# First attention with one product of query and key weights; cross-attention masks turned straight into place; projection by tile

## The chip, the cores and the metric

The kernel runs on one core of one Trainium2 chip. The metric is the device time of one execution in microseconds (us); lower is better. Kernels are compared by the median of several executions. One further execution, taken by the hardware profiler, gives the trace. TensorE multiplies matrices into PSUM, VectorE (DVE), ScalarE (ACT) and GpSimd (POOL) work element by element, and SyncE (SP) issues nearly all the transfers (DMAs).

## The reference

One decoder layer on 2048 tokens of width 256, in float32:

```
# 1: causal self attention, one head of 256, no output projection
q = x @ Wq.T;  k = x @ Wk.T;  v = x @ Wv.T            # x: layer-normed tokens
x = x0 + softmax(causal(q @ k.T) / 16) @ v
# 2: cross attention, 16 heads of 16, over 1601 context tokens
logits = (qh @ kh.T) / 4 + mask * -1e9                # mask: [2048, 1601], an input
x = x + softmax(logits) @ vh @ Wo + bo
# 3: block: layer norm, causal self attention with 16 heads, then
#    a layer of 16 experts (1024 wide), two for each token; residuals
```

The first attention's scores are `x Wq^T Wk x^T`: the two projections enter them only through the product of the two weights. The wrapper adds a layer norm ahead of each part.

## The kernel before, in words

The program is written engine by engine: each engine runs its own list, and semaphores order the lists against each other. It has the stages A (first attention), B (cross attention), C (the block's attention) and the experts.

**Ahead of stage A.** TensorE transposes the three weights Wq, Wk, Wv (L1673 to L1678, twelve transposes of 128x128 into three PSUM banks), and VectorE copies each bank to `wT` (L1768). TensorE then transposes the normed tokens to `xnT` (`pe_turn`, L320), and VectorE copies those (`dve_turn`, L329). With `xnT` it makes the queries and keys (L1682 to L1689): sixteen groups of two matmuls with 512 columns, on four PSUM banks in turn, a query group and a key group alternately. ScalarE empties the query groups into `qT` (scaled by -1/16), VectorE the key groups into `kT` (L1777). The values follow (`pe_values`, L349), and then the score loop (`attention_a_pe`), whose scores are `qT` against `kT`. When the values are done, SP and GpSimd also begin to scale the cross attention's mask, tile by tile, into a DRAM tensor `mask2` (`sync_scale`, `pool_scale`); that runs beside stage A.

**Stage B** runs through 4 query blocks of 512 queries; each has 4 head groups of 4 heads, and each group 13 steps, one for 128 keys (`slot` in the code, 208 in all). A step has the scores with queries in the rows, for the row minima of the next group (`score`, L641; VectorE adds the mask and takes the minimum, L825), the scores with keys in the rows (`chunk`, L667), two heads of which VectorE adds the turned mask to (L848) and two GpSimd (L974), the exponentials (ScalarE, L778) and the products with the values (L693). The order inside a step is written out by hand in `steps`.

Everything that isn't a `chunk` or `values` goes through a ring of two score buffers of two PSUM banks each: `y_claim` makes TensorE wait until the buffer used two items earlier is free, `y_taken` makes the engine that empties it wait until it is full. All engines count the same order of items.

The mask for the `chunk` scores has to stand with keys in the rows: 13 tiles of 128x512 for each query block (`mask_turned(kt)`). TensorE transposes a tile (`turn`, L649), which SP has loaded from `mask2` to a stage of two places (`load_stage`, L1051). For the first query block ScalarE copies the tile straight into its place (L752). For the other three the tile goes another way: there is a turn in every third step from step 13 on (`turn_in`), ScalarE copies to a staging tile that lies in `causal` (`turned_stage`, L749), SP writes that to the DRAM tensor `mask2T` (L1063), and reads it back into its place (L1074) when the last head group of the query block before has used the old tile.

When a query block's four groups are done, its heads are normalised (`heads`, VectorE, L859 and L863), transposed (`headsT`) and projected (`project`): eight matmuls fill one score buffer with four tiles of 128x256 (L735), VectorE adds all four to the residual in one instruction (L876) and takes layer-norm statistics (L881, L884). Two steps later `norm` normalises them.

At step 28, SP also issues a zero fill of two DRAM tensors for the experts (L1085, L1087), and three weights.

Of the kernel before, what the change touches and what calls it, by code (L numbers as in the profile page):

```python
# [19 lines left out]
F32 = mybir.dt.float32  # L20
# [52 lines left out]
def decoder_program(nc, a):  # L73
    ctx = ExitStack()
    with ctx:
# [27 lines left out]
        half_neg = sb("half_neg", [P, NT])  # L103
# [8 lines left out]
        kT = probsT_mem[:, 2 * NT * P:4 * NT * P].rearrange("p (a t) -> p a t", a=2)  # L112
# [15 lines left out]
        stat6 = xnT[:, 0, 1808:1808 + 6 * NT].rearrange("p (t s) -> p t s", s=6)  # L128
        meanvar = xnT[:, 0, 1904:1904 + 2 * NT].rearrange("p (t s) -> p t s", s=2)
# [41 lines left out]
        qa_mm, qa_q, qa_k = sem("qa_mm"), sem("qa_q"), sem("qa_k")  # L171
# [20 lines left out]
        mask2T = nc.dram_tensor("mask2T", [KC * (NQB - 1), P, QB], F32).ap()  # L192
# [107 lines left out]
        def pool_rstd(pool, n, last):  # L300
# [7 lines left out]
            pool.tensor_tensor(rstd[:, :], rstd[:, :], half_neg[:, :], ALU.pow).then_inc(ln.rstd, 1)  # L308
# [78 lines left out]
        class HeadsStage:  # L387

            def __init__(self, name, causal_keys):
# [4 lines left out]
                self.parts = 2 if causal_keys else 3  # L394
                self.y_num = {"score": 1, "turn": 1, "shifts": GH // self.unit_banks, "heads": 1,
                              "headsT": 2 // self.unit_banks, "project": 2 // self.unit_banks, "first_pair": 1}
# [8 lines left out]
                self.y_free = [sem(f"{name}_y_free{n}") for n in range(3 if causal_keys else 2)]  # L405
# [7 lines left out]
                if self.masked:  # L413
# [3 lines left out]
                    self.turned_out = sem(name + "_turned_out")  # L417
                    self.turned_in = [sem(f"{name}_turned_in{n}") for n in range(2)]
# [80 lines left out]
            def steps(self, slot):  # L499
# [21 lines left out]
                for kind, late in (("headsT", 1), ("project", 2), ("norm", 4)):  # L521
                    n = self.finished(slot, at + late)
                    if n is not None and n % NG == NG - 1:
                        yield kind, n

            def program(self):
# [15 lines left out]
                yield self.chunks, "project", last  # L542
# [57 lines left out]
        turned_stage = causal[:, BANK:3 * BANK].bitcast(F32)  # L600

        def mask_here(eng, n, kt):


            j = KC * (BLOCKS[n][0] - 1) + kt
            if j < 0:
                wait_freed(eng, B, "turn", kt)
            else:
# [1208 lines left out]
```

## Time and profile before

| | |
|---|---|
| median of 3 runs | 2121.42 us (2118.93 to 2121.65) |
| the profiled execution's own time | 2121.39 us |
| its span, first to last instruction | 2119.6 us |
| TensorE busy | 1744.9 us, 82% |
| VectorE busy | 1396.8 us, 66% |
| ScalarE busy | 1156.7 us, 55% |
| GpSimd busy | 776.5 us, 37% |
| moved by DMA | 220.36 MB, 104 GB/s |

The shares are means over the whole span; the stages differ in what limits them. The span begins with the first instruction and ends with the last; the execution's time holds a little more around it.

### The profile page before, as it was taken

Reading aid. Unit: us, or ns where it says so; the run is one execution under the profiler, and the core shown is the slowest. Engines: PE = TensorE matmul, PEld = TensorE weight load, DVE = VectorE, ACT = ScalarE, POOL = GpSimd, SP = SyncE. Lnnn points to the kernel's source line nnn. Section 1 sums busy time; section 2 is a strip of 40 time slices with the busy share of each in tenths; the row PEclk is TensorE's granted clock in tenths of the full one; section 3 lists DMA queues with packets and bytes.
Section 4 is the critical chain, followed back from the end, with each engine's and each line's share of the span. In section 5 each row is a group of like instructions: output and inputs, shape, how many; then the busy total and the mean of one; then the engine's idle time right before and its main releaser. Section 6 shows DMA issues by size and latency. Waiting matters only on the chain. (4 is left out here: it accounts for less than half of the span.)

```text
span 2119.6 us, 28434 instructions
## 1 busy us (share of the span) xinstructions
PE 1744.9 (82%) x9640; PEld 827.9 (39%) x9640; DVE 1396.8 (66%) x2926; ACT 1156.7 (55%) x1596; POOL 776.5 (37%) x518
## 2 busy tenths in 40 slices
PE   6889878885888888888888578999999996099994
PEld 4556622221232223222222344433333324078883
DVE  5233278894989998999998657888898843211113
ACT  2221124884878887888788235656656672022221
POOL 3056142663656665667664251111011000501110
PEclk9999967997999999999999889999999997599997
DMA  5966134457534363324220052111000002135554
GB/s 160 106 232 227 71 119 113 117 138 210 175 104 121 108 186 105 98 79 150 71 71 1 16 159 72 36 36 31 23 27 19 1 1 86 51 115 199 202 168 154
DMA packets 156134, 220.36 MB, mean 104 GB/s; under 512 B 16747, under 2 KB 118516, under 8 KB 156002
## 3 DMA queue, kind: packets, MB, share of 16 engines
q1 hardware_dynamic: 152930, 213.31, 34.4%
q0 software_dynamic: 3072, 5.40, 0.7%
q8 instruction: 70, 1.15, 0.2%
q14 instruction: 62, 0.51, 0.1%
HBM read 167.58 MB, written 53.76 MB: 104 GB/s over the span
## 5 line engine op out<-in xcount | busy, mean ns | idle before, releaser
L825 DVE CUSTOM_DVE_ANT_0 pS<-pS,k_mem 128x800 f32<-128x800 f32 (+1 forms) x512 | 499.8, 1007 | 88.6 <-PE pS L641 65.9
L778 ACT ACTIVATE probsT_mem<-probsT_mem 128x1024 f32<-128x1024 f32 (+1 forms) x416 | 435.8, 1051 | 10.6 <-DVE probsT_mem L848 7.8
L693 PE MATMUL pV<-probsT_mem,v_aug 128*17 128x512 f32 (+4 forms) x2944 | 369.2, 573 | 2.0 <-ACT probsT_mem L778 1.8
L641 PE MATMUL pS<-k_mem,qm_mem 115*128 115x512 bf16 (+2 forms) x1024 | 277.8, 355 | 108.2 <-DVE xnT L825 72.9
L767 ACT ACTIVATE probsT_mem<-pS 128x1024 f32<-128x1024 f32 (+3 forms) x320 | 273.1, 896 | 151.0 <-PE pS L667 80.5
L974 POOL TENSOR_TENSOR probsT_mem<-probsT_mem,x_mem 128x1024 f32<-128x1024 f32 x120 | 283.7, 2364 | 149.9 <-ACT probsT_mem L765 142.6
L765 ACT ACTIVATE probsT_mem<-pM 128x512 f32<-128x512 f32 (+1 forms) x390 | 232.3, 596 | 90.3 <-PE pM L667 77.5
L974 POOL TENSOR_TENSOR probsT_mem<-probsT_mem,xnT 128x1024 f32<-128x1024 f32 (+1 forms) x75 | 177.2, 2362 | 127.1 <-ACT probsT_mem L765 122.1
L641 PEld LDWEIGHTS pS<-k_mem,qm_mem 115*128 115x128 bf16 x1024 | 67.5, 99 | 376.2 <-DVE xnT L825 221.2
L828 DVE TENSOR_REDUCE x_mem<-pT 128x1 f32<-128x512 f32 x253 | 166.1, 682 | 23.2 <-PE pT L641 22.8
L667 PE MATMUL pS<-qm_mem,k_mem 115*128 115x512 bf16 (+3 forms) x640 | 176.7, 349 | 2.6 <-ACT probsT_mem L767 1.1
L848 DVE TENSOR_TENSOR probsT_mem<-pT,x_mem 128x1024 f32<-128x1024 f32 x128 | 155.9, 1218 | 0.0
L641 PE MATMUL pT<-k_mem,qm_mem 115*128 115x512 bf16 (+3 forms) x424 | 144.1, 356 | 14.2 <-DMA qm_mem<-fq_parts 6.6
L667 PE MATMUL pM<-qm_mem,k_mem 115*128 115x512 bf16 (+1 forms) x390 | 149.2, 382 | 4.3 <-ACT probsT_mem L765 3.0
L667 PE MATMUL pT<-qm_mem,k_mem 115*128 115x512 bf16 (+1 forms) x416 | 125.2, 383 | 5.8 <-DVE probsT_mem L848 4.9
L988 POOL CAST x_mem<-x_mem 128x16 bf16<-128x16 f32 x16 | 3.5, 220 | 319.8 <-PE pT L641 133.1
L1395 PE MATMUL pS<-probsT_mem,k_mem 128*128 128x256 f32 x512 | 115.2, 384 | 1.2 <-DVE probsT_mem L1442 1.2
L1361 POOL DMA_INDIRECT y_rows<-probsT_mem,qm_mem x32 | 31.1, 972 | 209.5 <-DVE probsT_mem L1533 204.6
L1430 ACT ACTIVATE probsT_mem<-pS,qm_mem 128x256 f32<-128x256 f32 x128 | 52.8, 471 | 99.4 <-PE pS L1395 99.3
L1395 PEld LDWEIGHTS pS<-probsT_mem,k_mem 128*128 128x128 f32 x512 | 98.6, 193 | 15.4 <-issue 1.6
L934 POOL TENSOR_SCALAR k_mem<-k_mem 128x1601 f32<-128x1601 f32 x16 | 68.2, 4260 | 95.7 <-DMA k_mem<-in_mask_1x1xSxS_fk 95.5
L825 DVE CUSTOM_DVE_ANT_0 pT<-pT,causal 128x128 f32<-128x128 f32 (+3 forms) x171 | 83.6, 510 | 26.5 <-PE pT L641 26.1
(226 smaller groups left out, 2552.5 us busy)
## 6 DMA issues: line engine op xcount, KB each, us to landing
k_mem<-in_L_ffn_fc_w SPq DMA_DIRECT2D x32, 1024.0 KB, 7.7
k_mem<-mask SPq DMA_DIRECT2D x64, 400.5 KB, 3.2
k_mem<-mask SPq DMA_DIRECT2D x64, 400.0 KB, 3.3
k_mem<-in_mask_1x1xSxS_fk SPq DMA_DIRECT2D x16, 800.5 KB, 4.5
mask<-k_mem SPq DMA_DIRECT2D x16, 800.5 KB, 4.0
xnT<-mask SPq DMA_DIRECT2D x48, 256.0 KB, 3.5
mask2T<-causal SPq DMA_DIRECT2D x36, 256.0 KB
qm_mem<-cq_parts SPq DMA_DIRECT2D x112, 64.0 KB, 3.1
```

What stands on the lines that cost most here:

```text
L641: mm = pe.matmul(y_bank(st, k)[:, at:end], st.q[0:CROWS, n % 3, r, tq * P:(tq + 1) * P], st.keys[0:CROWS, GH * g + r, start + at:start + e ...
L667: mm = pe.matmul(out[0:rows, 0:QB - off], st.keys[0:CROWS, GH * g + r, kt * P:kt * P + rows], st.q[0:CROWS, n % 3, r, off:QB], start=True, ...
L693: mm = pe.matmul(pV[r * OW:r * OW + VW, off:QB], v_aug[0:rows, kt, GH * g + r, :], st.probs_of[0:rows, what % 4, r, off:QB], start=kt == 0 ...
L765: act.activation(out, scores, ACT.Copy).then_inc(st.copied, 1)
L767: act.activation(out, scores, ACT.Exp, scale=-1.0).then_inc(st.probs, 1)
L778: act.activation(out, out, ACT.Exp, scale=-1.0).then_inc(st.probs, 1)
L825: dve.tensor_tensor_reduce(scores, scores, mask, 1.0, FAR, ALU.add, ALU.min, out)\
L828: dve.tensor_reduce(out, scores, AX.X, ALU.min).then_inc(st.y_free[k % st.units], 1)
L848: ins = dve.tensor_tensor(st.probs_of[0:rows, slot % 4, pair, :], scores[0:rows, :, :], mask_turned(kt)[0:rows, :].unsqueeze(1).to_broadca ...
L934: pool.tensor_scalar(mask_rows[t % 2], mask_rows[t % 2], NEG_SCALE, None, ALU.mult)\
L974: pool.tensor_tensor(sums, sums, mask_turned(kt)[0:rows, :].unsqueeze(1).to_broadcast([rows, 2, QB]), ALU.add).then_inc(st.pool_added, 1)
L1395: mm = pe.matmul(pS[:, q, f % 2 * CAP:(f % 2 + 1) * CAP], w1_sb[:, j, b, f * P:(f + 1) * P], slot_xT[:, j, b, :], start=b == 0, stop=b == 1)
```

## The change

- The product `Wq^T Wk` is made once, by four matmuls straight from the raw weights; only Wv is still transposed. The queries are made with the product (eight groups, all emptied by ScalarE), and stage A's scores take `xnT` itself in the place of `kT`.
- The layer-norm statistics move out of `xnT` to a tile of their own, as `xnT` now lives through stage A; the constant -0.5 becomes one column.
- A mask tile for a later query block is turned three steps after the last head group of the query block before has used its place, one in each step, and ScalarE copies it straight into that place. `mask2T` and `turned_stage` go.
- In stage B the projection is cut into four items, one for a tile, in four successive steps, each with a score buffer of its own. Stage C's two pieces stay as they were. `norm` comes three steps later in stage B.

```diff
-        half_neg = sb("half_neg", [P, NT])
+        half_neg = sb("half_neg", [P, 1])
-        kT = probsT_mem[:, 2 * NT * P:4 * NT * P].rearrange("p (a t) -> p a t", a=2)
-        stat6 = xnT[:, 0, 1808:1808 + 6 * NT].rearrange("p (t s) -> p t s", s=6)
+        stats = sb("stats", [P, 8 * NT])
+        stat6 = stats[:, 0:6 * NT].rearrange("p (t s) -> p t s", s=6)
...
+                self.pieces_of = [(t, 1) for t in range(TQ)] if self.masked else [(0, 2), (2, 2)]
...
             def turn_in(self, slot):
                 if self.masked and slot < KC - 2:
                     return slot + 2
-                if self.masked and slot >= KC and slot % 3 == 1 and (slot - KC) // 3 < KC * (NQB - 1):
-                    return KC + (slot - KC) // 3
+                n, kt = self.chunk(max(slot - 3, 0))
+                if self.masked and slot >= 3 and BLOCKS[n][1] == NG - 1 and BLOCKS[n][0] < NQB - 1:
+                    return KC * (BLOCKS[n][0] + 1) + kt
...
-                for kind, late in (("headsT", 1), ("project", 2), ("norm", 4)):
+                steps = [("headsT", 1, None), ("norm", 7 if self.masked else 4, None)]
+                steps += [("project", 2 + p if self.masked else 2, p) for p in range(len(self.pieces_of))]
...
                 if kind == "project":
-                    wait_freed(pe, st, "headsT", what)
-                    for tq in range(TQ):
-                        at = tq % (2 * st.unit_banks) * D
-                        if at == 0:
-                            k = y_claim(pe, st, y)
+                    n, p = what
+                    wait_freed(pe, st, "headsT", n)
+                    k = y_claim(pe, st, y)
+                    first, tiles = st.pieces_of[p]
+                    for j in range(tiles):
+                        at = (first + j) * P
                         for b in range(2):
-                            mm = pe.matmul(y_bank(st, k)[:, at:at + D], st.headsT[:, b, tq * P:(tq + 1) * P],
+                            mm = pe.matmul(y_bank(st, k)[:, j * D:(j + 1) * D], st.headsT[:, b, at:at + P],
                                            w_sb[:, 3, b, :], start=b == 0, stop=b == 1)
...
                     if what >= KC:
-                        if what > KC:
-                            act.wait_ge(st.turned_out, 16 * (what - KC))
-                        out = turned_stage
+                        last = st.first[NG * (what // KC) - 1] + kt
+                        act.wait_ge(st.dve_added, last + 1)
+                        act.wait_ge(st.pool_added, last + 1)
...
-                        sp.dma_start(mask2T[turned - KC, 0:rows, :], turned_stage[0:rows, :])\
-                          .then_inc(st.turned_out, 16)
...
-                        sp.dma_start(mask_turned(kt)[0:rows, :], mask2T[j, 0:rows, :]).then_inc(st.turned_in[j % 2], 16)
...
-                    mm = pe.matmul(pS[:, n, 0:w], qT[:, b, t * P:(t + 1) * P], kT[:, b, c:c + w],
+                    mm = pe.matmul(pS[:, n, 0:w], qT[:, b, t * P:(t + 1) * P], xnT[:, b, c:c + w],
...
-            for w in range(3):
-                for h in range(2):
-                    for b in range(2):
-                        mm = pe.transpose(pS[:, w, b * D + h * P:b * D + (h + 1) * P],
-                                          w_raw[:, w, h, b * P:(b + 1) * P], ident[:, :])
-                mm.then_inc(wT_done, 1)
-            pe.wait_ge(wT_ready, 3)
+            for b in range(2):
+                for o in range(2):
+                    mm = pe.matmul(pS[:, 0, b * D:(b + 1) * D], w_raw[:, 0, o, b * P:(b + 1) * P], w_raw[:, 1, o, :],
+                                   start=o == 0, stop=o == 1)
+            mm.then_inc(wT_done, 1)
+            for h in range(2):
+                for b in range(2):
+                    mm = pe.transpose(pS[:, 1, b * D + h * P:b * D + (h + 1) * P], w_raw[:, 2, h, b * P:(b + 1) * P],
+                                      ident[:, :])
+            mm.then_inc(wT_done, 1)
+            pe.wait_ge(wT_ready, 2)
             pe_turn(pe, 0, 0, xn)
             pe.wait_ge(xT_ready, 8)
-            for i in range(16):
-                w, h, c = i % 2, i // 2 % 2, i // 4
+            for i in range(8):
+                h, c = i % 2, i // 2
...
-            for j in range(8):
-                h, c = j % 2, j // 2
-                dve.wait_ge(qa_mm, 2 * j + 2)
-                dve.tensor_copy(kT[:, h, c * BANK:(c + 1) * BANK], pS[:, (2 * j + 1) % 4, :]).then_inc(qa_k, 1)
```

## Rows read from the trace of the kernel before

**Rows 1.** Busy time of each engine by stretch, granted TensorE clock, DMA share

```profile
53.00:106.00 53.00, 47.25 (x164) 29.54 (x164) 13.84 (x22) 10.92 (x24) 0.88 (x1) 0.97 0.99 106
...
901.00:954.00 53.00, 45.21 (x267) 13.15 (x264) 51.41 (x91) 46.97 (x64) 37.20 (x20) 1.00 0.28 79
```

**Rows 2.** Timeline of TensorE, 48 to 262: start, us, operation, count, idle before

```profile
49.15 1.47 PE L1676 MATMUL pS<-ident,k_mem 128*128 128x128 f32 x12
56.19 5.02 PE L320 MATMUL pS<-ident,x_mem 128*128 128x128 f32 x32 [5.57 <-DVE k_mem L1770]
62.79 27.73 PE L1687 MATMUL pS<-xnT,k_mem 128*128 128x512 f32 x64 [1.58 <-DVE xnT L329]
90.36 13.98 PE L349 MATMUL pT<-k_mem,xnT 128*128 128x256 f32 x64
...
253.40 7.20 PE L1153 MATMUL pM<-h_mem,probsT_mem 128*128 128x257 f32 x32 [0.83 <-ACT probsT_mem L1173]
```

**Rows 3.** Timeline of VectorE, 49 to 57, and its last normalisations in finer cut

```profile
49.70 4.65 DVE L297 TENSOR_SCALAR x_mem<-x_sb,xnT,rstd 128x256 f32<-128x256 f32 x10
...
52.28 2.06 DVE L297 TENSOR_SCALAR x_mem<-x_sb,xnT,rstd 128x256 f32<-128x256 f32 x2
...
54.27 1.87 DVE L1770 COPY k_mem<-pS 128x512 f32<-128x512 f32 x3
```

**Rows 4.** Timeline of GpSimd, 30 to 60

```profile
50.75 3.13 POOL L919 MEMSET k_mem<- 3x1601 bf16 x1 [10.44 <-PE pS L1676]
```

**Rows 5.** Timeline of ScalarE, 60 to 70

```profile
64.81 0.60 ACT L1726 ACTIVATE qm_mem<-pS 128x512 f32<-128x512 f32 x1 [29.62 <-PE pS L1687]
```

**Rows 6.** Timeline of SP's queue at the end of the mask scaling

```profile
221.22 1.74 SPq L1045 DMA_DIRECT2D k_mem<-mask  x4
```

**Rows 7.** Timeline of VectorE, mask additions in head groups 1 and 14

```profile
349.25 1.22 DVE L848 TENSOR_TENSOR probsT_mem<-pT,x_mem 128x1024 f32<-128x1024 f32 x1
...
352.96 1.22 DVE L848 TENSOR_TENSOR probsT_mem<-pT,x_mem 128x1024 f32<-128x1024 f32 x1
...
1049.89 1.22 DVE L848 TENSOR_TENSOR probsT_mem<-pT,x_mem 128x1024 f32<-128x1024 f32 x1
...
1052.88 1.22 DVE L848 TENSOR_TENSOR probsT_mem<-pT,x_mem 128x1024 f32<-128x1024 f32 x1
```

**Rows 8.** Timeline of TensorE at the first query block's projection

```profile
602.12 3.69 PE L735 MATMUL pS<-w_sb,h_mem 128*128 128x256 f32 x16 [0.76 <-DVE xnT L825]
```

**Rows 9.** Timeline of VectorE, heads and projection of the first query block

```profile
594.27 0.26 DVE L859 RECIPROCAL rsum<-pS 128x16 f32<-128x16 f32 x1
...
595.01 1.00 DVE L825 CUSTOM_DVE_ANT_0 pS<-pS,k_mem 128x800 f32<-128x800 f32 x1
...
605.91 1.23 DVE L876 TENSOR_TENSOR x_sb<-pS,x_sb 128x1024 f32<-128x1024 f32 x1 [3.00 <-PE pS L735]
...
608.77 0.98 DVE L825 CUSTOM_DVE_ANT_0 pS<-pS,k_mem 128x801 f32<-128x801 f32 x1
```

**Rows 10.** Timeline of SP's queue around the zero fill

```profile
464.84 0.51 SPq L1063 DMA_DIRECT2D mask2T<-causal  x1
465.69 0.67 SPq L1085 DMA_DIRECT2D slots_in<-k_mem  x1
...
496.22 1.19 SPq L1045 DMA_DIRECT2D k_mem<-mask  x2
```

**Rows 11.** Waits, 440 to 560: who waited for whom, us, times, longest

```profile
ACT causal L753 <- DMA mask2T<-causal: 22.8, 1, 22.8
```

**Rows 12.** Timeline of VectorE at the end of the stall

```profile
503.25 1.00 DVE L825 CUSTOM_DVE_ANT_0 pS<-pS,k_mem 128x801 f32<-128x801 f32 x1 [19.49 <-DMA k_mem<-mask]
...
507.27 1.00 DVE L825 CUSTOM_DVE_ANT_0 pS<-pS,k_mem 128x801 f32<-128x801 f32 x1 [1.88 <-PE pS L641]
```

**Rows 13.** Timeline of VectorE at the last projection

```profile
1183.38 1.22 DVE L876 TENSOR_TENSOR x_sb<-pS,x_sb 128x1024 f32<-128x1024 f32 x1 [6.02 <-PE pS L735]
```

**Rows 14.** DMA issues of the page: KB each, median us to landing

```profile
xnT<-mask SPq DMA_DIRECT2D x48, 256.0 KB, 3.5
```

More of the change, by code:

```diff
@@ L404, in __init__ @@
                 self.y_full = sem(name + "_y_full")
-                self.y_free = [sem(f"{name}_y_free{n}") for n in range(3 if causal_keys else 2)]
+                self.y_free = [sem(f"{name}_y_free{n}") for n in range(3)]
                 self.min_ready = sem(name + "_min_ready")
@@ L520, in steps @@
                     yield "heads", self.finished(slot, at)
-                for kind, late in (("headsT", 1), ("project", 2), ("norm", 4)):
+                steps = [("headsT", 1, None), ("norm", 7 if self.masked else 4, None)]
+                steps += [("project", 2 + p if self.masked else 2, p) for p in range(len(self.pieces_of))]
+                for kind, late, p in steps:
                     n = self.finished(slot, at + late)
                     if n is not None and n % NG == NG - 1:
-                        yield kind, n
+                        yield kind, n if p is None else (n, p)
             def program(self):
@@ L541, in program @@
                 yield self.chunks, "headsT", last
-                yield self.chunks, "project", last
+                for p in range(len(self.pieces_of)):
+                    yield self.chunks, "project", (last, p)
             def last_item(self, item):
@@ L598, in wait_item @@
                 eng.wait_ge(st.y_free[k % st.units], k // st.units + 1)
-        turned_stage = causal[:, BANK:3 * BANK].bitcast(F32)
         def mask_here(eng, n, kt):
[L605 to L608, printed above, removed]
-                eng.wait_ge(B.turned_in[j % 2], 16 * (j // 2 + 1))
+            wait_freed(eng, B, "turn", KC * BLOCKS[n][0] + kt)
         def mask_turned(kt):
@@ L872, in heads_dve @@
                         dve.wait_ge(bias_added, 1 if st.masked else 2)
-                    tiles = 2 * st.unit_banks
-                    for t in range(TQ * done, TQ * (done + 1), tiles):
-                        k = y_taken(dve, st, y)
-                        dve.tensor_tensor(resid[:, t:t + tiles, :],
-                                          y_bank(st, k).rearrange("p (t d) -> p t d", d=D),
-                                          resid[:, t:t + tiles, :], ALU.add).then_inc(st.y_free[k % st.units], 1)
-                    wait_freed(dve, st, "project", what)
+                    n, p = what
+                    first, tiles = st.pieces_of[p]
+                    t = TQ * done + first
+                    k = y_taken(dve, st, y)
+                    dve.tensor_tensor(resid[:, t:t + tiles, :],
+                                      y_bank(st, k)[:, 0:tiles * D].rearrange("p (t d) -> p t d", d=D),
+                                      resid[:, t:t + tiles, :], ALU.add).then_inc(st.y_free[k % st.units], 1)
+                    if p < len(st.pieces_of) - 1:
+                        continue
+                    for m in range(len(st.pieces_of)):
+                        wait_freed(dve, st, "project", (n, m))
                     for t in range(TQ * done, TQ * done + TQ):
@@ L1006, in heads_pool @@
                         cleared += 1
-                if kind == "project":
+                if kind == "project" and what[1] == len(st.pieces_of) - 1:
                     t = TQ * done
@@ L1013, in heads_pool @@
                     if st.causal_keys:
-                        wait_freed(pool, st, "project", what)
+                        for m in range(len(st.pieces_of)):
+                            wait_freed(pool, st, "project", (what[0], m))
                         pool.tensor_tensor(x_sb[:, t:t + TQ, :], x_sb[:, t:t + TQ, :], h_sb[:, t:t + TQ, :], ALU.add)\
@@ L1570, in _ @@
             sp.wait_ge(val_ready, KC + NT)
-            sp.wait_ge(qa_mm, 16)
+            sp.wait_ge(qa_mm, 8)
             sync_scale(sp)
@@ L1767, in _ @@
             dve_norm(dve, 0, x_sb, xn, val_range["c"])
-            for w in range(3):
-                dve.wait_ge(wT_done, w + 1)
-                dve.tensor_copy(wT[:, w, :, :].rearrange("p b o -> p (b o)"), pS[:, w, :]).then_inc(wT_ready, 1)
+            for n, w in enumerate((0, 2)):
+                dve.wait_ge(wT_done, n + 1)
+                dve.tensor_copy(wT[:, w, :, :].rearrange("p b o -> p (b o)"), pS[:, n, :]).then_inc(wT_ready, 1)
             dve.wait_ge(val_mm, KC)
```

52 lines of the change are left out of this document (15 added, 37 removed).

## The prediction

> **What bounds the kernel now.** I read the busy time by stretch first, then the timelines of the engines in the two stretches that the diff touches, then the waits. Two stretches matter, and they have different limits.
>
> Ahead of the first attention, TensorE sets the pace. In the second fortieth of the span it is the only engine that is nearly full, at a granted clock of 0.97, which is 2.4 GHz for almost all of the stretch [rows 1]. Its timeline shows why: the 32 matmuls of the queries and keys (L1687, 64 records) fill 27.73 us without a gap of note, the value projection follows at once, and the score loop behind it [rows 2]. Ahead of the 27.73 us stands a gap of 5.57 us in which TensorE waits for VectorE's copies of the transposed weights [rows 2, 3].
>
> In the cross attention VectorE sets the pace: 51.41 of 53 us in an undisturbed stretch [rows 1]. Each step costs it two or three row minima and one mask addition. So what TensorE or ScalarE does there is free, unless it holds one of the two score buffers (a pair of PSUM banks each) that VectorE is fed through. The masks' turning does hold one: with a turn in every step the first step takes 352.96 - 349.25 = 3.71 us, without turns 1052.88 - 1049.89 = 2.99, so a turn costs 0.72 us of the path [rows 7]. The projection holds one longer: TensorE computes four tiles into one buffer for 3.69 us [rows 8], VectorE idles 3.00, then adds and takes statistics from 605.91 to 608.77, 2.86 us. Together 5.86 [rows 9], at three query blocks' ends in the loop. And once there is a stall of 19.49 us [rows 12], while SP's queue carries 8.2 MB of zero fill (4096 rows of 257 and of 256 floats, from the shapes) [rows 10].
>
> **The change, part by part.** The sum is made against the profiled execution's 2121.39 us, which is 1.8 above its span of 2119.6 and 0.03 below the median of the three runs.
>
> *Product of the weights.* Of the 32 matmuls 16 stay: 27.73 / 2 = 13.87 us leave, at the same clock. They are on the path, since nothing else is as long there: ScalarE alone now empties the buffers, at 0.60 us a group [rows 5] against 27.73 / 16 = 1.73 of TensorE, with four buffers. The VectorE copies that go (L1777) lay in TensorE's shade and are worth nothing. The product itself is four matmuls of 256 columns, 13.98 / 32 = 0.437 each by the value projection's row [rows 2], 1.75 us, in place of eight of twelve transposes (8 / 12 of 1.47 = 0.98). The 0.77 more lies inside the 5.57 us gap and costs nothing; with that cover gone it would cost 0.77. VectorE makes two weight copies in place of three: 1.87 / 3 = 0.62 off the path, because TensorE's next transposes wait for the last copy. Front: -14.5.
>
> One term is uncertain there. The signal that frees GpSimd's memset (L919, 50.75 to 53.88) comes behind the transposes [rows 4]. Of VectorE's ten normalisations beside it the first eight took 52.28 - 49.70 = 2.58 us, 0.32 each, the last two 2.06, which is 1.4 too long [rows 3]. The signal now comes 0.77 later. If the memset then misses the normalisations, 1.4 us more are gained, 15.9 in all; if it holds VectorE through its whole length, to 53.88 + 0.77 = 54.65, four normalisations follow that and the copies start at about 55.9 in place of 54.27, so that 12.8 are left. I keep the delay as it stands, between the two. The Trainium skill (SBUF — State Buffer, "Who interferes with whom") has it that VectorE in a two-port mode and GpSimd exclude each other for a whole instruction, whoever issues first. By that rule it would be the 12.8; the trace agrees in part only, since normalisations still ran at 0.32 from 50.75 to 52.28, inside the memset's row.
>
> *The mask scaling behind it.* It starts when the value projection ends and so moves 14.5 us forward, into the key loads, with the transfers 0.99 busy [rows 1]. Even if it ended no earlier, the first loads of scaled rows, which wait for all of it, are issued at 221.22 [rows 6], and the attention would then end at about 253.40 + 7.20 - 14.5 = 246.1 [rows 2]. That is 25 us of cover. Without it the front's gain would shrink by as much as is missing.
>
> *Mask tiles straight into place.* The 39 turns stay, with TensorE's transposes and ScalarE's copy. Before, one stood in every third step, from step 13 on; now thirteen stand in a row, from the fourth step of the last head group of a query block to the third step of the next group. 3 and 13 have no common factor, so each position of a group got a turn three times before, and gets it three times now. 39 x 0.72 = 28 us stay as they are: 0, by an estimate of plus or minus 2. That a turn in every step costs no more than a single one is what the first group shows [rows 7]. ScalarE's new waits are for additions three steps back, and its own exponentials have waited for those already. On SP 39 writes and 39 reads of 256 KB go, with their waits; one stage load per step is issued in the crowded stretches, as in the first group.
>
> *The stall.* SP issues a turned tile's write at 464.84, after waiting for ScalarE's copy, and the fill from 465.69 [rows 10]. The mask rows that VectorE needs are issued at 496.22 behind it and used at 503.25 [rows 10, 12]. They remain behind the fill. What goes is, first, a stage load and a tile's write ahead of the fill: 0.5 MB, at 8.2 MB in the 30.5 us from 465.69 to 496.22 about 1.9 us (an estimate); second, SP's 0.85 us between the two; third, ScalarE's wait of 22.8 us for the second tile's write [rows 11], which kept a buffer after the rows had come, so that VectorE idled 1.88 us once more, ahead of 507.27 [rows 12]. Between 0 (another wait takes the place) and 1.9 + 0.85 + 1.88 = 4.6; I take -3.5, near the far end, as all three causes disappear. The Trainium skill (DMA: Bandwidth & Descriptors, "Queues, rings and completion order") states that on each DMA engine the descriptors of one ring are consumed in order. By that rule the rows can't pass the fill, and ScalarE's 22.8 us must not be read as a gain of 22.8; the trace agrees, with 7 us from issue to use at the fill's tail.
>
> *Projection by tile.* Each tile now takes a buffer of its own at the end of four successive steps. Per tile: at least VectorE's add, 1.23 / 4 = 0.31; at most TensorE's 3.69 / 4 = 0.92 uncovered plus the add, 1.23. The nearest rows are the heads' step, where a buffer is used the same way and VectorE's detour is 595.01 - 594.27 = 0.74 with no idle time [rows 9], and the turn's 0.72. I take 0.72. With the statistics, 2.86 - 1.23 = 1.63, a boundary costs 4 x 0.72 + 1.63 = 4.51 against 5.86: -1.35, three times -4.1. Bounds: -8.9 (0.31 each) and +2.2 (1.23 each). The normalisation moves three steps later, at the same price. After the last step all four tiles follow each other; the add behind the last shrinks from 1.22 to about 0.31 [rows 13]: -0.9, between that and 0.
>
> The statistics in a tile of their own, the one-column exponent and the second attention's two pieces change no count of instructions: 0.
>
> Sum: -14.5 - 3.5 - 4.1 - 0.9 = -23.0, and 2121.4 - 23.0 = 2098.4, said as 2098.
>
> **Rivals.** *Only the front gains.* The tiles cost 1.23 and the stall keeps its length: 2121.4 - 14.5 + 2.2 = 2109. For it: VectorE has no slack, so each extra buffer is felt [rows 1]. Against: the heads' detour with no idle [rows 9]. *All terms at their good ends:* 2121.4 - 15.9 - 4.6 - 8.9 - 0.9 = 2091. *The whole stall goes*, as ScalarE's wait would suggest: some 16 more, 2082. Against it: VectorE itself waits for the rows, not for the tile [rows 12]. *The gain is eaten* by the mask scaling or a lower clock: 2112 to 2121; 25 us of cover stand against it.
>
> *Slower: the crowded turns starve.* A tile's stage load is issued only after the turn two before it, by an SP that also waits for VectorE's row minima. If it lands late, TensorE stands at the turn, ahead of the scores queued behind it, and VectorE starves. From 23.0 / 39 = 0.6 us a turn this eats everything; at 1.5 us a turn, 2098 + 58 = 2156. Against it: such a load lands 3.5 us after its issue in the median [rows 14], with two steps to go, and the first group, with a load in every step, keeps to 3.71 us [rows 7].
>
> **How the numbers follow.** Forecast 0.60, with 2093 to 2104 as its own range; only the front 0.18; all good ends 0.12; whole stall 0.03; gain eaten 0.03; starved turns 0.04. About 0.2%, or 4 us, is what a measurement of this kernel can tell from no change. Faster by more: 0.60 + 0.18 + 0.12 + 0.03 + 0.01 = 0.94; within 0.02; slower 0.04. The range 2089 to 2110 takes in both neighbouring cases.
>
> **What would show it.** Right: the matmuls at the front fill about 13.9 us and the attention's first scores start about 14.5 earlier; the step lengths with turns stay at 3.71 in the crowded stretches; the four steps with tiles are each about 0.7 longer, the last by 1.6 more; the stall ends within 2 us of the mask rows' landing. Wrong: idle time of TensorE ahead of the turns on a stage load, VectorE idle about 1 us ahead of each tile's add, the mask scaling's end behind the attention's, or a low clock through the shortened front.

## The result and the profile after

The changed kernel takes 2103.26 us in the median of four runs (2100.42 to 2103.36), the kernel before 2120.65 us beside it. The ratio is 0.9914, with a 95% interval of 0.9899 to 0.9928. The forecast was 2098 (2089 to 2110). The profiled execution took 2103.36 us with a span of 2101.6, against 2121.39 and 2119.6, so 18.0 us have to be found between the two traces. 23.0 were forecast. All executions of all runs count as one state, but for one of the masks alone, which took 4091.13 us and is left out of its ratio.

**The front.** The timeline of TensorE in the changed kernel (start, us, operation, count, idle before) answers to [rows 2]:

```profile
49.43 1.89 PE L1656 MATMUL pS<-k_mem 128*128 128x256 f32 x8
...
55.89 5.20 PE L319 MATMUL pS<-ident,x_mem 128*128 128x128 f32 x32 [4.13 <-DVE k_mem L1754]
62.52 14.00 PE L1672 MATMUL pS<-xnT,k_mem 128*128 128x512 f32 x32 [1.43 <-DVE xnT L328]
76.36 13.98 PE L348 MATMUL pT<-k_mem,xnT 128*128 128x256 f32 x64
...
239.24 7.20 PE L1132 MATMUL pM<-h_mem,probsT_mem 128*128 128x257 f32 x32 [0.83 <-ACT probsT_mem L1152]
```

27.73 us have become 14.00, the weight product of 1.89 lies in the gap ahead, and the attention's last product starts at 239.24 in place of 253.40: 14.16 us. ScalarE, at 0.60 a group, now waits 1.12 between groups, so TensorE kept the pace. VectorE's and GpSimd's timelines there answer to [rows 3, 4]:

```profile
49.97 4.67 DVE L296 TENSOR_SCALAR x_mem<-x_sb,stats,rstd 128x256 f32<-128x256 f32 x10
54.56 1.27 DVE L1754 COPY k_mem<-pS 128x512 f32<-128x512 f32 x2
```

```profile
51.88 1.97 POOL L916 MEMSET k_mem<- 3x1601 bf16 x1 [11.09 <-PE pS L1661]
```

The memset's row starts 1.13 later and is 1.16 shorter, so it ends where it ended, at 53.85 in place of 53.88; the ten normalisations take 4.67 in place of 4.65 us.

**The stall.** SP's queue (the length is that of the issue, in which the queue stands) and VectorE behind it, answering to [rows 10, 12]:

```profile
443.36 0.68 SPq L1064 DMA_DIRECT2D slots_in<-k_mem  x1
444.09 12.11 SPq L1066 DMA_DIRECT2D y_rows<-k_mem  x1
456.24 16.17 SPq L1070 DMA_DIRECT2D w_sb<-in_L_ffn_k_w  x1
...
473.87 22.51 SPq L1043 DMA_DIRECT2D k_mem<-mask  x6
```

```profile
481.51 1.00 DVE L818 CUSTOM_DVE_ANT_0 pS<-pS,k_mem 128x801 f32<-128x801 f32 x1 [19.38 <-DMA k_mem<-mask]
...
483.56 0.99 DVE L818 CUSTOM_DVE_ANT_0 pS<-pS,k_mem 128x801 f32<-128x801 f32 x1
...
487.83 1.00 DVE L818 CUSTOM_DVE_ANT_0 pS<-pS,k_mem 128x801 f32<-128x801 f32 x1 [1.19 <-PE pS L635]
```

From the fill's issue to that of the mask rows it is still 30.5 us, and VectorE is idle for 19.38 in place of 19.49. What changed is the stretch behind: ScalarE's wait for a turned tile is gone, and the five steps after the stall, from one mask addition to the next, take 2.99, 5.00, 5.42, 3.14 and 3.94 us in place of 5.91, 5.19, 6.42, 4.31 and 3.94. The runs told of below bear this out. With the old masks (three profiles) the stall's step takes 22.47 to 23.55 us and the five behind it 23.7 to 25.8 together; with the new masks and the fill in one piece (seven profiles) 21.97 to 23.43 and 19.6 to 20.5.

**Projection by tile.** TensorE and VectorE at the first two tiles of the first query block, answering to [rows 8, 9]; the last rows are the fourth tile and the statistics:

```profile
580.40 1.10 PE L730 MATMUL pS<-w_sb,h_mem 128*128 128x256 f32 x4 [0.76 <-DVE xnT L818]
...
584.13 1.03 PE L730 MATMUL pS<-w_sb,h_mem 128*128 128x256 f32 x4
```

```profile
581.61 0.42 DVE L870 TENSOR_TENSOR x_sb<-pS,x_sb 128x256 f32<-128x256 f32 x1 [0.41 <-PE pS L730]
582.10 1.00 DVE L818 CUSTOM_DVE_ANT_0 pS<-pS,k_mem 128x801 f32<-128x801 f32 x1
...
585.36 0.42 DVE L870 TENSOR_TENSOR x_sb<-pS,x_sb 128x256 f32<-128x256 f32 x1
586.11 1.00 DVE L818 CUSTOM_DVE_ANT_0 pS<-pS,k_mem 128x800 f32<-128x800 f32 x1 [0.34 <-PE pS L635]
...
594.22 0.42 DVE L870 TENSOR_TENSOR x_sb<-pS,x_sb 128x256 f32<-128x256 f32 x1
594.78 1.41 DVE L878 BATCH_NORM_STATS2 stats<-x_sb 128x6 f32<-128x256 f32 x4
```

VectorE idles ahead of the addition or ahead of the next score minimum. Between mask additions these four steps take 4.95, 4.01, 5.05 and 5.19 us; without a tile they take 3.94, 2.99, 3.94 and 2.99. So a boundary costs 1.01 + 1.02 + 1.11 + 2.20 = 5.34 us, against 5.86 before.

**The end of the cross attention and behind it.** Here the sum lost. TensorE's last projection takes 5.21 us in place of 3.72, and VectorE's additions follow it, in the place of the one of [rows 13]:

```profile
1160.54 0.42 DVE L870 TENSOR_TENSOR x_sb<-pS,x_sb 128x256 f32<-128x256 f32 x1 [5.25 <-PE pS L730]
1161.95 0.42 DVE L870 TENSOR_TENSOR x_sb<-pS,x_sb 128x256 f32<-128x256 f32 x1 [0.99 <-PE pS L730]
1162.82 0.43 DVE L870 TENSOR_TENSOR x_sb<-pS,x_sb 128x256 f32<-128x256 f32 x1 [0.44 <-PE pS L730]
1163.68 0.42 DVE L870 TENSOR_TENSOR x_sb<-pS,x_sb 128x256 f32<-128x256 f32 x1 [0.44 <-PE pS L730]
```

The reason is the clock. The windows of TensorE (stretch, its length, busy time and count, granted clock, DMA share, GB/s) of the changed kernel and of the kernel before, at the same place of the program:

```profile
1148.00:1152.00 4.00, 2.32 (x18) 1.00 0.01 4
1152.00:1156.00 4.00, 2.36 (x15) 0.83 0.00 0
1156.00:1160.00 4.00, 2.89 (x11) 0.50 0.00 0
1160.00:1164.00 4.00, 3.64 (x14) 0.81 0.00 0
```

```profile
1170.10:1174.10 4.00, 2.28 (x18) 1.00 0.00 0
1174.10:1178.10 4.00, 2.39 (x18) 1.00 0.00 0
1178.10:1182.10 4.00, 2.89 (x15) 1.00 0.00 0
1182.10:1186.10 4.00, 1.25 (x6) 1.00 0.27 91
```

Before the clock fell, TensorE's work was alike in both: 18 matmuls and 2.3 of 4 us busy in the first window. But in the execution after, the granted clock was at 0.50, which is 1.2 GHz, when the last projection began, and in the one before at 1.00, which is 2.4 GHz, until the projection had ended. The way from the last mask addition to the projection, with the last heads in it, also grew, from 8.75 to 9.62 us.

How far each profiled execution is ahead of the profile of before, at the same instruction, in us (the runs to the right are told of below):

| point | changed | again | front alone | masks alone | projection whole | tiles alone |
|---|---|---|---|---|---|---|
| end of the first attention | 14.2 | 14.8 | 13.5 | -0.8 | 14.2 | -0.9 |
| first scores of the cross attention | 16.3 | 16.9 | 15.5 | 1.3 | 16.0 | 1.3 |
| its head group 4 | 22.4 | 24.9 | 17.4 | 9.4 | 23.6 | 3.3 |
| its head group 14 | 22.1 | 23.3 | 16.1 | 2.4 | 20.8 | 6.7 |
| behind its last projection | 20.4 | 21.4 | 12.4 | 2.6 | 18.1 | 2.9 |
| end of the span | 18.0 | 21.1 | 12.1 | 2.1 | 16.1 | 1.6 |

(Groups 4 and 14 are not alike in turns: before, those of a block were spread over all its groups, now they stand at its end, so the column of the masks reads high at group 4.)

### The profile page after: what moved, and what is told of

The parts are those of the page before. It is cut to its first block and busy times, and to the rows that moved or that the text cites. A ratio compares the mean times of both kernels' runs of the same rounds, so it can differ in the third digit from the quotient of the medians.

```text
span 2101.6 us, 28244 instructions
## 1 busy us (share of the span) xinstructions
PE 1732.8 (82%) x9608; PEld 823.0 (39%) x9608; DVE 1396.3 (66%) x2929; ACT 1156.4 (55%) x1596; POOL 774.7 (37%) x518
## 5 line engine op out<-in xcount | busy, mean ns | idle before, releaser
L821 DVE TENSOR_REDUCE x_mem<-pT 128x1 f32<-128x512 f32 x253 | 166.2, 683 | 23.1 <-PE pT L635 22.7
L635 PE MATMUL pT<-k_mem,qm_mem 115*128 115x512 bf16 (+3 forms) x424 | 144.1, 356 | 14.8 <-DMA qm_mem<-fq_parts 6.9
```

The source lines that it names most:

```text
L635: mm = pe.matmul(y_bank(st, k)[:, at:end], st.q[0:CROWS, n % 3, r, tq * P:(tq + 1) * P], st.keys[0:CROWS, GH * g + r, start + at:start + e ...
L821: dve.tensor_reduce(out, scores, AX.X, ALU.min).then_inc(st.y_free[k % st.units], 1)
```

## The experiments

**The same kernel again.**

> The changed kernel once more, on the chip of the next three runs, as their reference. Both theories: 2103.3 us, 17.4 us under the kernel before on the same chip, within 1.5 us. It also tells what a second profiled execution of the same instructions gives for the stretches whose clock differed between the two profiles: the query split of 14.0 us at 1.00 of the clock, and the last projection of stage B, 5.2 us where the kernel before took 3.7. If these two come out otherwise here, they are properties of one execution and not of the change.

It took 2101.31 us beside 2123.82, ratio 0.9900 (0.9885 to 0.9914). The query split is as fast as in the first profile after, 14.00 us, and so it is in every later run, those without the front's edit too; the last projection is slow again. But the two profiles of the same instructions are 3.1 us apart: 1.4 of it in the step of the stall (22.01 us here, 23.43 there), 1.2 at the start of the experts. So no single profile tells differences below 3 us, and steps must be compared where no stall lies between.

**The first part alone.** The edit is the front's part of the diff; masks and projection stay.

```
-            for i in range(16):
-                w, h, c = i % 2, i // 2 % 2, i // 4
+            for i in range(8):
+                h, c = i % 2, i // 2
...
```

> The kernel before with the first part of the change alone: product of the two weights, the normalised tokens as keys, statistics in a buffer of their own. Masks and projection are as before. Theory as predicted: 14.5 us less than before, 2106.1 us. Theory from the two traces: 14.2 us in the front, and some 2 us more where the query split of the second attention runs at a higher clock, so 16.3 us less, 2104.4 us. Rival: the front's gain alone makes up the whole difference of the changed kernel, 17.4 us, 2103.3 us, and the other two parts cancel.

Measured: 2106.46, ratio 0.9916 (0.9904 to 0.9929), by the ratio 17.8 us less (15.1 to 20.4). 16.3 and 17.4 lie inside, 14.5 just outside. The profile shows where: 13.5 us at the end of the first attention (14.2 and 14.8 in the two of the changed kernel), and then 2 more at the query split. But the next run, which has the old front, is 2 us ahead there too. The windows of TensorE over the split, first in the kernel before, then with the masks alone:

```profile
272.00:276.00 4.00, 2.88 (x16) 0.74 0.00 0
276.00:280.00 4.00, 3.53 (x4) 0.50 0.00 0
280.00:284.00 4.00, 4.00 (x10) 0.90 0.00 0
```

```profile
272.00:276.00 4.00, 2.42 (x16) 1.00 0.00 0
276.00:280.00 4.00, 2.76 (x7) 1.00 0.00 0
280.00:284.00 4.00, 4.00 (x11) 1.00 0.02 8
```

So the 2 us belong to the one profiled execution of before, not to the change. The profiled execution of this run was its slowest of five, 2109.24; it loses 3.7 us from group 14 to behind the last projection, where its clock fell to 0.50.

**The second part alone.**

```
-                    act.activation(out[0:rows, :], y_bank(st, k)[0:rows, 0:QB], ACT.Copy)\
+                    act.activation(mask_turned(kt)[0:rows, :], y_bank(st, k)[0:rows, 0:QB], ACT.Copy)\
...
-                        sp.dma_start(mask_turned(kt)[0:rows, :], mask2T[j, 0:rows, :]).then_inc(st.turned_in[j % 2], 16)
```

> The kernel before with the second part alone: the turned mask tiles are written straight to their place, the turns spread over the steps, and no row copies through memory. Theory as predicted: 3.5 us less, 2117.2 us, the turns free and the stall shorter by 1.9 us of transfers and 0.85 us of queue time. Theory from the two traces: the stall itself (VectorE 19.4 us idle behind the zero fill) keeps its length to 0.3 us; the steps behind it give 4.1 us and the turns in crowded steps take 1.5 us back, so 2.6 us less, 2118.0 us. Rival: the turns starve the crowded steps, slower by over 4 us.

The edit is that of the changed kernel, with the turns thirteen in a row, not spread as the expectation has it. Measured: 2123.03 beside 2123.82, ratio 0.9999 (0.9990 to 1.0008): between 2.1 us less and 1.7 more. That excludes the predicted 3.5 as the part's net worth, and the theory from the traces, 2.6, by a little. Its steps say part of why. The stall's step is 21.97 us with the new masks and 22.47 in the run with the old ones, and the five behind it 19.6 against 24.6. So the part gains some 4 us there once the two turns that left those steps are taken off (1.44). But the thirteen turns in a row (their steps are the crowded ones) cost 9.3 us at each of three block borders, 28.0 in all, where the spread ones had cost 26.5. And two dips of the clock, in its groups 0 and 9 (0.78 to 0.88 of it granted over the steps they lengthen), add 1.5 and 2.0 us. Still this profiled execution, 2119.26, was the fastest of the run; what held the median 3.8 us above it the profile can't show and stays open.

**The third part undone.**

```
-                self.pieces_of = [(t, 1) for t in range(TQ)] if self.masked else [(0, 2), (2, 2)]
+                self.pieces_of = [(0, TQ)] if self.masked else [(0, 2), (2, 2)]
```

> The changed kernel with one thing undone: stage B projects a finished query block whole, four tiles and their residual addition in one step, as before; norm stays at its new step. Theory as predicted: the tile form is worth 1.35 us at each of three block borders and 0.9 us at the end, so this is 5.0 us slower than the changed kernel, 2108.3 us. Theory from the two traces: the four tiles cost about 1.0 us each and not 0.72, so the tile form is worth 0.55 us at each border, 1.7 us in all, and loses about as much at the end of the stage, where four small additions follow one another: within 1.7 us of the changed kernel, 2103 to 2105 us.

Measured: 2105.21, ratio 0.9917, against 2101.31 for the changed kernel on the same chip: 3.9 us, between the two expectations, with the two intervals (0.9904 to 0.9930 and 0.9885 to 0.9914) overlapping. In the profiles groups 4, 8 and 12, which hold the borders, take 58.44, 58.41 and 55.52 us against 58.01, 58.09 and 54.95: 1.3 us in all for the tiles. At the end, with the clock low in both, the whole form gives back 2.7 us and the tiles 1.9, some 0.8 for the tiles. The rest of the 3.9 the profiles do not show.

**The third part alone.**

```
-                self.y_num = {..., "project": 2 // self.unit_banks, ...}
+                self.y_num = {..., "project": 1, ...}   # with pieces_of and its users
```

> The kernel before with the third part alone: projection of a finished query block by tile, with norm at its new step. Theory as predicted: 4.1 us at the three borders and 0.9 us at the end, 5.0 us less than before. Theory from the run with the whole projection: 0.4 to 1.1 us at a border, 2 us in all, and 1.3 us at the end, 3 us less than before. Rival: without the crowded turns of the new mask part the tiles fall into other steps, and the gain goes: within 1 us of the kernel before.

Measured: 2120.25 beside 2121.39, ratio 0.9991 (0.9982 to 0.9999): by the ratio 0.2 to 3.8 us less. The predicted 5.0 is outside, the 3 from the other run inside. From its first scores to group 14 it gets 5.4 us further ahead. But 1.6 of it is a step of group 4 in which the kernel before ran at 0.73 of the clock, and 2.1 are the steps behind the stall, which the tiles do not touch; that leaves 1.7. At the last projection it loses 3.8, with the clock at 0.50.

**What a tile costs: half the product.**

```
-                        for b in range(2):
+                        for b in range(1 if st.masked else 2):
...
```

This kernel leaves out the second of the two products of each tile, so its result lacks half of the heads.

> The changed kernel with half of the projection of the second attention left out: of the two products that make a tile's sum only the first is made (its output lacks the other half of the heads). Everything else, VectorE's addition too, stands. Theory: what the tile adds to a step is VectorE's wait for TensorE, so a product of about 0.5 us less shortens each of the twelve tiles by about 0.4 to 0.5 us, 5 to 6 us in all. Rival: the price is VectorE's own addition, the bank and the handing over, so the steps keep 4.95, 4.01, 5.05 and 5.19 us and only the end of the stage, where four tiles follow one another, gets shorter by up to 2 us.

The steps took 4.66, 3.85, 4.77 and 5.09 us. TensorE's time on the tile fell from 1.03-1.10 to 0.60-0.67 us, and the price of the first three tiles from 1.01, 1.02 and 1.11 to 0.72, 0.86 and 0.83. VectorE no longer idles ahead of its addition. That is neither theory in full: 0.16 to 0.29 us less a tile, not 0.4 to 0.5. What it shows is that a tile with 0.60-0.67 us of TensorE costs what a turn costs, whose four transposes take TensorE 0.60-0.63 us and which VectorE never reads (4.66, 3.85 and 4.77 us at the same places of a group in the crowded steps). The price goes with how long TensorE is busy filling a score buffer, and hardly with who empties it. Whether VectorE then waits for the buffer or for the scores that TensorE does later, these runs do not separate. The median, 2098.18, is 3 us under the changed kernel's, but the intervals overlap (0.9875 to 0.9913 here, 0.9885 to 0.9914 there).

**The same tile elsewhere in its step.** All four moved behind the product of the VectorE-masked heads, so that the mask addition (1.22 us, 1.14 to the next start) runs beside them.

```
                 yield "chunk", 1
+                for p in range(len(self.pieces_of) if self.masked else 0):
+                    n = self.finished(slot, 5 + p)
+                    if n is not None and n % NG == NG - 1:
+                        yield "project", (n, p)
...
-                steps += [("project", 2 + p if self.masked else 2, p) for p in range(len(self.pieces_of))]
+                if not self.masked:
+                    steps += [("project", 2, p) for p in range(len(self.pieces_of))]
```

> The changed kernel with the four projection tiles of a block moved inside their step: from its end to the place behind the product of the VectorE-masked heads, so that VectorE's mask addition of 1.14 us runs while TensorE projects. Theory: the tile costs 1.0 us and not the 0.72 predicted since VectorE, which sets the step, waits 0.41 us for TensorE's product and then 0.2 to 0.3 us for the next score behind it; with the addition ahead of it the tile costs its own 0.42 us and a little: 0.5 us a tile, so 12 tiles give 6 us, with the changed kernel at 2101 to 2103.3 us this comes to 2095 to 2097 us. Rival: the price of a tile is that it holds a bank of the double-buffered scores, which no place in the step mends: within 1 us of the changed kernel.

Measured: 2105.68, ratio 0.9931 (0.9913 to 0.9949): no gain, rather a loss. The tiles in the steps of 3.94 us did as hoped (4.35 and 4.34, so 0.41 and 0.40 for a tile, VectorE's own addition), the one in the step of 2.99 between them did not (4.10). But the step in which the shift values are made grew from 7.90, 7.90 and 5.42 us to 10.30, 9.56 and 7.39. The timelines of VectorE and GpSimd there:

```profile
603.77 1.00 DVE L823 CUSTOM_DVE_ANT_0 pS<-pS,k_mem 128x800 f32<-128x800 f32 x1 [3.69 <-PE pS L640]
```

```profile
592.96 0.24 POOL L1022 TENSOR_SCALAR rstd<-stats 128x4 f32<-128x4 f32 x1 [3.70 <-DVE stats L886]
...
594.49 2.35 POOL L976 TENSOR_TENSOR probsT_mem<-probsT_mem,xnT 128x1024 f32<-128x1024 f32 x1 [0.17 <-POOL rstd L1025]
597.09 2.37 POOL L976 TENSOR_TENSOR probsT_mem<-probsT_mem,xnT 128x1024 f32<-128x1024 f32 x1 [0.26 <-DVE xnT L831]
599.59 0.22 POOL L990 CAST xnT<-xnT 128x16 bf16<-128x16 f32 x1
```

GpSimd takes the deviations with the last tile. That now stands ahead of its own mask addition of the same step, so GpSimd waits 3.70 us for the statistics, runs its additions late, and splits the shift values 2.8 us after VectorE has made them (596.80), where it was 1.1 (599.54 to 600.66). TensorE gets them late, and VectorE waits 3.69.

**The same for the turns.**

```
-                if self.turn_in(slot) is not None:
-                    yield "turn", self.turn_in(slot)
...
                 yield "chunk", 1
+                if self.turn_in(slot) is not None:
+                    yield "turn", self.turn_in(slot)
```

> The changed kernel with the turn of a mask tile moved inside its step: behind the product of the VectorE-masked heads instead of ahead of it. Theory: a turn costs 0.72 us at its old place since its four transposes stand ahead of the product for which VectorE waits; behind it they run under VectorE's addition of 1.14 us, and 50 turns lose most of their 0.72 us: 15 to 35 us less, 2068 to 2088 us. Rival: TensorE is near its own limit in these steps (each of its columns counts wherever it stands) or the bank that a turn holds delays the next scores: within 4 us of the changed kernel.

Measured: 2088.11, ratio 0.9846 (0.9829 to 0.9863). The crowded steps read 3.62, 4.27 and 3.52 us where they had been 3.85, 4.77 and 3.71, so thirteen turns cost 6.1 us in place of 9.3. The gain between the profiled executions is 12.9 us (2100.26 to 2087.34), short of the expected 15 to 35: a turn keeps 0.47 us of its 0.72. The timeline of TensorE and of VectorE in this run:

```profile
519.64 0.63 PE L643 MATMUL pS<-ident,xnT 128*128 128x128 f32 x4 [0.25 <-DVE xnT L818]
```

```profile
520.30 1.22 DVE L841 TENSOR_TENSOR probsT_mem<-pT,x_mem 128x1024 f32<-128x1024 f32 x1
...
522.06 1.00 DVE L818 CUSTOM_DVE_ANT_0 pS<-pS,k_mem 128x800 f32<-128x800 f32 x1 [0.54 <-PE pS L635]
```

The addition runs straight behind the minimum now, but the score that follows still comes 0.54 late.

**The fill in pieces.**

```
-                if kind == "values" and what == 2 * KC:
+                if kind == "values" and 2 * KC <= what <= 2 * KC + SLOTS // P:
...
+                        sp.dma_start(slots_in.rearrange("(p s) d -> p s d", p=P)[:, i:i + 1, :],
+                                     empty_slot.unsqueeze(1)).then_inc(zero_out, 16)
...
```

The second buffer is cut in the same way, and the three weights' loads move behind the last piece.

> The changed kernel with the zero fill of the expert buffers cut into 32 pieces for each buffer (131 KB a piece), two pieces issued in each step from the step of the old fill on, and the weights of the next stage after the last piece. Same bytes, same queue. Theory as predicted: the mask rows stand behind the fill in the queue's transfers, so the stall of VectorE is the time of the fill's 8.4 MB; in pieces each row waits for 0.26 MB at most, the step of 22 to 23.5 us returns to 3.9 us and the slow steps behind it to 18.9 us together, so some 19 to 20 us less than the changed kernel: 2082 to 2084 us. Rival: the bytes are what counts, wherever they go; the pieces then slow 32 steps by 0.6 us each and the sum is the same, 2100 to 2104 us. Second rival: the wait is SP's own time for issuing, and two more issues in each step delay the loads of masks and queries: slower than the changed kernel.

Measured: 2083.28, ratio 0.9819 (0.9803 to 0.9836). Head group 2 takes 47.69 us, which is 0.34 above an undisturbed one, where it had 66.7 to 68.5. SP's queue shows the mask rows between the pieces:

```profile
449.45 0.32 SPq L1043 DMA_DIRECT2D k_mem<-mask  x1
449.81 0.43 SPq L1067 DMA_DIRECT2D slots_in<-k_mem  x1
450.28 0.43 SPq L1069 DMA_DIRECT2D y_rows<-k_mem  x1
454.35 0.32 SPq L1043 DMA_DIRECT2D k_mem<-mask  x1
```

No piece takes longer than 0.67 us to issue, and the DMA share of the stretch (432 to 480) is 0.52, so the same bytes pass unseen. Both rivals fall as they were put. That the rows go to another queue, with the fill left whole, was not tried.

**What paid, together.** The last two edits in one kernel:

> The changed kernel with the two edits that paid, together: the zero fill in 32 pieces for each buffer, and the turn of a mask tile behind the product of the VectorE-masked heads. Theory: the two lie in different steps and add. The pieces took 20 us of steps out of the profile (group 2 of the second attention from 66.7 to 47.7 us), the turns' place 12.0 us (group 0 from 54.1 to 52.0, three query blocks by 3.3 each); from 2101.3 us this gives 2069 us, 2066 to 2072. Rival: the pieces are issued in steps 28 to 60, over the crowded turns of steps 41 to 54, whose loads of 0.26 MB share SP's queue with them; once a turn costs 0.5 us and not 0.7 these loads have less time, and the turns wait for their stage: 2074 us or more.

Measured: 2068.97, ratio 0.9745 (0.9731 to 0.9760): 52 us under the kernel before, as forecast from the two single runs. Group 2 takes 47.69 and the crowded group 51.90, as in the single runs, so the turns did not starve. With the first three tiles of a block moved too:

```
+                for p in range(len(self.pieces_of) - 1 if self.masked else 0):
+                    n = self.finished(slot, 5 + p)
+                    if n is not None and n % NG == NG - 1:
+                        yield "project", (n, p)
...
```

> The same two edits, and of the four projection tiles of a block the first three moved behind the product of the VectorE-masked heads, the last left at the end of its step. Theory: when all four were moved, the steps of the tiles got shorter by 1.3 us for each border, but the step of the shift values got longer by 2 us, since GpSimd takes the inverse deviations with the last tile and, once this stood ahead of its own mask addition, came late to all that followed; with the last tile at its old place the first three give 0.5 us at each of three borders, and the shift step stays at 5.4 and 7.9 us: 1.5 us under the run with two edits, which is at the limit of what the runs can tell. Rival: the shift step grows by the moved tiles as such; it then is 1.5 us or more above the run with two edits.

Measured: 2068.16, ratio 0.9743 (0.9729 to 0.9758). The shift steps are back at 7.90, 7.91 and 5.43 us, which settles the loss above: it was GpSimd's place for the last tile. The tile steps are 4.34, 4.10, 4.34 and 5.09, 1.3 us less a border; the time itself can't be told from the run without the move.

## Why the prediction came out as it did

The time fell inside the range, 5.3 us above the point. By its own steps:

- *Front, -14.5.* Right: 14.16 us (14.8 in the repetition), in the matmuls, with ScalarE idle behind each group. Of the 0.62 for the third weight copy only 0.30 arrived in this profile, since the first copy starts 0.29 later; in the repetition it starts at 53.95, 0.32 earlier than before. The open term of the memset came out at the value taken, between its bounds, a guess that came right: of the ten normalisations a single one is long, 1.77 us from 52.23, and it ends 0.15 us behind the memset's row; before it was one too, 1.75 us from 52.28, and 0.15 behind. So the delay is 1.4 us in both. The Trainium skill (SBUF — State Buffer, "Who interferes with whom") has the second of the two engines block for the whole instruction. The trace agrees for this normalisation; the bound of 12.8 did not come because the memset's row ended at 53.85 and not at 54.65.
- *Cover of the mask scaling.* Held: its first loads of scaled rows are issued at 223.78, 2.6 later than before (221.22), and the attention ends at 246.4, 22.7 behind them.
- *Turns, 0.* Right within its bounds: the crowded steps that take 2.99 to 3.03 without a turn take 3.70 to 3.86, and 28.0 us stand for 26.5, so +1.5. What the prediction did not ask is whether the 28 us are needed: a third of a turn's price was its place in the step.
- *Stall, -3.5.* The size is right, at about -4, but by luck, as two of its three causes are wrong. The 1.9 us of transfers and the 0.85 of SP's queue did not come: from the fill's issue to that of the rows it stayed 30.5 us. The gain lies behind the stall, where ScalarE's wait for the turned tile was read to hold a buffer: the term of 1.88 was the right one, and too small. That the fill in one piece makes the stall was shown by cutting it. How it does so is told by the queue alone: the rows were not even issued until 30.5 us after the fill, as SP's queue stood for 12.11 us in issuing the fill's second half and 16.17 in issuing the weight behind it. The Trainium skill (DMA: Bandwidth & Descriptors, "Queues, rings and completion order") has each ring consumed in order. The traces fit that, with 7.6 us from the rows' issue to their use, but most of the delay lies ahead of the rows' issue.
- *Projection by tile, -4.1.* This is the step that failed. A tile was priced at 0.72 us by the turn and by VectorE's detour for the heads; it costs 1.0 to 1.1. The borders gave 0.5 us each against the profile of before, 1.3 us in all three against the whole form in the changed kernel. Its upper bound for 1.23 a tile comes to +2.1 and not +2.2. The turn was the wrong neighbour for the reason that the run with half the product shows: what is paid is TensorE's time on the buffer, 0.60-0.63 us for a turn and 1.03-1.10 for a tile.
- *End, -0.9.* The tiles are worth about 0.8 there, but at the lower clock the last projection took 1.5 us more and the way to it 0.9 more. The clock falls there in eleven of the thirteen profiles, with the old front and with the whole projection too, and not in that of the masks alone or in the profile of before; what decides it stays open.
- *Outside the steps.* The profile of before held 2.1 us of low clock at the query split, which no other profile repeats, and the profile after lost 2.4 us behind the cross attention, of which its repetition shows 0.3. These cancel in part. Around and behind the normalisation of a finished block (`norm`) the clock dips in groups 4 and 8: with `norm` at its old step this costs 1.6 us in the profile of before, 3.2 in that of the front alone and 2.6 in that of the masks alone; with `norm` three steps later it costs 0 to 1.8 in ten profiles. So the move that the prediction put at "the same price" may have gained some 1.4 us on the mean; no run moves `norm` alone.

"Only the front gains" was the nearer of the rivals: the runs of the parts alone give 17.8, 0.2 and 1.9 us, so most of their sum is the front's, though not because the tiles cost 1.23 each.

## What to carry to other kernels

Here a use of a shared buffer cost the path about what its producer needed to fill it, and less where the consumer had other work in hand at that moment; so price it first by the producer's row, and then ask where in the step it could stand. This stall behind a large transfer went when the transfer was cut, and not when what stood ahead of it was trimmed. And profile the same instructions twice before reading differences of a few us out of two traces.

## What the runs showed of the hardware

- A DMA issue can hold its queue for long: behind the first 4.2 MB of the fill the issue of the second took 12.11 us of SP's time, and behind both that of a weight 16.17, where issues of 131 KB took 0.43 to 0.67.
- The Trainium skill (DMA: Bandwidth & Descriptors, "Rules for kernel authors") asks for 1 MiB and more in a DMA for full bandwidth. Here pieces of 131 KB made the kernel about 18 us faster, since what counted was how soon the rows behind them came, not the fill's rate.
- The granted clock fell in some executions and not in others over the same instructions of a stretch: at the query split (16.13 us in the profile of before, 14.00 in the others), at the last projection (5.21 to 6.30 us in ten profiles with the full product, 3.72 in two) and in single head groups (1.5 to 2.0 us).
- The memset of three rows took 3.13 us in one profile and 1.97 in the other, with VectorE's normalisations beside it delayed by the same 1.4 us, all of it in one of them, which ended 0.15 us behind the memset.
